# Key/value projection of a gated cross-attention block: scaled fp16 pairs in place of fp32r pairs and three bf16 parts

**Profile.** How to read it: one execution, slowest core, us unless ns; L and a number is a source line. 1 busy time by engine, 2 the same in 40 slices (tenths; PEclk the granted TensorE clock), 3 DMA queues, 4 the chain that set the end, 5 groups by cost and what they waited for, 6 DMA issues and landing times.

```text
span 2710.2 us, 49526 instructions
## 1 busy us (share of the span) xinstructions
PE 2588.1 (95%) x18370; PEld 1872.0 (69%) x18370; DVE 1658.9 (61%) x2808; ACT 1454.9 (54%) x3102; POOL 928.8 (34%) x865
## 2 busy tenths in 40 slices
PE   7998999999999999999999988875899999999999
PEld 6776888888888888888888877663455455554444
DVE  5665777777777787777777877775544444430000
ACT  3333888888788888878788766673211111110000
POOL 3552344545445444454544755665000000000000
PEclk9998999999999999999999999986999999999999
DMA  4226455555544546446454566757423333334441
GB/s 154 79 63 199 113 152 130 135 127 150 152 125 137 134 114 182 125 131 136 120 151 125 147 163 182 183 140 235 161 96 100 109 107 107 93 98 137 148 123 71
DMA packets 274321, 361.45 MB, mean 133 GB/s; under 512 B 113569, under 2 KB 222625, under 8 KB 269345
## 3 DMA queue, kind: packets, MB, share of 16 engines
q1 hardware_dynamic: 274080, 358.29, 47.0%
HBM read 252.17 MB, written 56.89 MB: 114 GB/s over the span
## 4 chain that ended last, share of the span: by engine, by line
issue 35%; POOL 31%; PE 30%; DMA 2%; DVE 1%; SPq 0%; POOLq 0%; ACT 0%; DVEq 0%
PE ps L1350 19%; POOL krs L607 13%; PE ps L1377 10%; POOL oinv L628 4%; POOL osum L623 3%; POOL kms L603 3%; POOL qrs L585 2%; POOL osum L626 2%; POOL oatt L633 1%; DMA stage<-x_normalised 1%; POOL oinv L630 1%; POOL qms L582 1%; DMA attention<-oatt 1%; POOL cn L655 0%; DMA wraw<-in_wffn 0%
## 5 line engine op out<-in xcount | busy, mean ns | idle before, releaser
L1255 PE MATMUL ps<-wkhi,chi 128*125 128x512 f32 x1536 | 671.3, 437 | 8.9 <-DVE wklo L910 5.0
L1255 PE MATMUL ps<-wkhi,clo 128*125 128x512 f32 x1536 | 610.3, 397 | 0.0
L1255 PE MATMUL ps<-wklo,chi 128*125 128x512 f32 x1536 | 609.6, 397 | 0.0
L1102 DVE TENSOR_TENSOR plo<-pf,phi 125x448 f16<-125x448 f32 x768 | 545.6, 711 | 88.4 <-ACT phi L822 86.9
L831 ACT ACTIVATE pf<-ps 125x448 f32<-125x448 f32 x768 | 418.9, 545 | 291.2 <-PE ps L1273 288.1
L1350 PE MATMUL ps<-xnTh,w12q 128*128 128x512 f16 (+1 forms) x1408 | 481.6, 356 | 3.8 <-ACT xnTh L847 3.8
L1350 PE MATMUL ps<-xnTl,w12q 128*128 128x512 f16 (+1 forms) x1408 | 480.8, 355 | 0.0
L822 ACT ACTIVATE phi<-pf 125x448 f16<-125x448 f32 x768 | 443.9, 578 | 5.3
L1297 PE MATMUL ps<-val,phi 125*128 125x97 bf16 x3072 | 337.1, 210 | 37.7 <-DVE plo L1102 37.5
L607 POOL TENSOR_TENSOR krs<-kms,mhalf 125x8 f32<-125x8 f32 x192 | 345.7, 1801 | 15.1 <-POOL kms L603 0.2
L1255 PEld LDWEIGHTS ps<-wkhi,clo 128*125 128x125 f32 x1536 | 287.1, 187 | 73.7
(11 more groups left out here) (95 smaller groups left out, 3302.6 us busy)
## 6 DMA issues: line engine op xcount, KB each, us to landing
craw<-in_ctx SPq DMA_DIRECT2D x193, 500.0 KB, 4.5
gbuf<-in_wffn SPq DMA_DIRECT2D x33, 1024.0 KB, 6.9
wraw<-in_wffn SPq DMA_DIRECT2D x66, 512.0 KB, 5.8
kst<-kpair SPq DMA_DIRECT2D x128, 250.0 KB, 7.3
hid<-hidden SPq DMA_DIRECT2D x7, 2816.0 KB, 12.5
hidden<-hh SPq DMA_DIRECT2D x66, 256.0 KB, 2.1
kst<-kpair SPq DMA_DIRECT2D x128, 125.0 KB, 2.5
qT<-q_pairs SPq DMA_DIRECT2D x256, 56.0 KB, 3.2
```

What stands on the lines that cost most here:

```text
L1102: dve.tensor_tensor(plo[0:KW, e % 6, :, :], pf[0:KW, e % 6, :].rearrange("p (t n) -> p t n", t=2), phi[0:KW, e % 6, :, :], ALU.subtract).t ...
L1255: mm = pe.matmul(bank(pt)[0:KW, :], a[:, pt, kc, :], w[:, kc, :], start=(kc == 0 and n == 0), stop=(kc == KC - 1 and n == 2))
```

**Starting point.**

| | before |
|---|---|
| median of three runs | 2710.05 us |
| the profiled execution | 2711.99 us, span 2710.2 us |
| TensorE (PE) busy | 2588.1 us, 95% |
| VectorE (DVE) busy | 1658.9 us, 61% |
| ScalarE (ACT) busy | 1454.9 us, 54% |
| GpSimd (POOL) busy | 928.8 us, 34% |
| mean granted clock of TensorE | 0.977 of full speed |

**Computes.**

```python
# x: (8, 224, 1024), ctx_2048: (8, 750, 1024), Wq, Wk, Wv: (1024, 1024), 32 heads of 32
def _L0_xattn_ref(x, context, Wq, Wk, Wv):
    q = x @ Wq.T
    kv = jnp.concatenate([context @ Wk.T, context @ Wv.T], axis=-1)
    kv = kv.reshape(b, m, NHEADS, HEAD_DIM, 2)
    k, v = kv[..., 0].transpose(0, 2, 1, 3), kv[..., 1].transpose(0, 2, 1, 3)
    q, k = _rmsnorm(q), _rmsnorm(k)          # over the 32 elements of a head, eps 1e-6
    attn = softmax(einsum('bhnd,bhmd->bhnm', q, k) * HEAD_DIM ** -0.5)
    return einsum('bhnm,bhmd->bhnd', attn, v) # heads side by side

x = x + tanh(g_xattn[0]) * _L0_xattn_ref(_layernorm(x), ctx_2048, Wq, Wk, Wv)
x = x + tanh(g_ffn[0]) * _L0_ffn_ref(_layernorm(x), w1, w2, w3)   # ternary weights, sigmoid(x1) * x2
```

**Modification.** Context, the K/V weights and V become pairs of fp16 numbers, each multiplied first by a power −1/2 of a sum of squares that the chip takes itself. V goes from three bf16 parts and a column of ones (97 columns a head) to two fp16 parts and the ones (65 columns). Context tiles in SBUF are padded with zeros from 125 to 128 columns. To have the scales, all 48 context tiles (500 KB each) are also streamed through SBUF in the first stage, four in each step, and ScalarE squares and sums them. The K/V weights have two buffers, and the next group is split one chunk at a time within the units instead of at a group's start. The scales are taken out again in the K normalisation's epsilon and in the attention output's factor.

```diff
-VW = 3 * DH + 1
+VW = 2 * DH + 1
...
-        wkhi = sb(ab, "wkhi", [P, KC, 512], F32R)
-        wklo = sb(ab, "wklo", [P, KC, 512], F32R)
+        wk0 = sb(ab, "wk0", [P, 2, KC, 512], F16)
...
+        wk1 = sb(ab, "wk1", [P, 2, KC, 512], F16)
+        wkp = (wk0, wk1)
...
+        chi = sb(ab, "chi", [P, 2, KC, P], F16)
+        clo = sb(ab, "clo", [P, 2, KC, P], F16)
...
-        val = sb(pb, "val", [P, 3, KT, HG, VW], BF16)
+        val = sb(pb, "val", [P, 3, KT, HG, VW], F16)
...
+            def load_stream(n):
+                wait(sp, cssq_ready, n - 3)
+                sp.dma_start(cstream[:, n % 4, :, :], ctx_d[n, :, :, :]).then_inc(stream_in[n % 4], 16)
...
+            def ctx_squares(n):
+
+                act.wait_ge(stream_in[n % 4], 16 * (n // 4 + 1))
+                wait(act, cssq_ready, n)
+                act.activation(cjunk[:, :, :], cstream[:, n % 4, :, :], ACT.Square,
+                               accum_out=cssq[:, n:n + 1]).then_inc(cssq_ready, 1)
...
+                    for n in stream_tiles(i, c):
+                        ctx_squares(n)
...
+            act.wait_ge(csc_ready, NC // CB)
             ctx_high(0, 0, 0, 16)
-
-            def group_b(g):
-                if not (isinstance(g, int) and g == 0):
-                    w_high(g)
...
-                act.activation(chi[:, par, :, :], craw[:, slot, :, :], ACT.Copy).then_inc(chi_ready, 1)
-
+                act.activation(chi[:, par, :, 0:KW], craw[:, slot, :, :], ACT.Copy,
+                               scale=csc[:, T % NC:T % NC + 1]).then_inc(chi_ready, 1)
...
                     if j == 3 and behind(k, t, 1):
-                        act.wait_ge(vres_ready, Tb + 1)
-                        act.activation(val[0:KW, vp, vt, :, 2 * DH:3 * DH], vres[0:KW, :, :], ACT.Copy
-                                       ).then_inc(v2_ready, 1)
...
+                    if projects(k) and (w_next(u)[1], r) in W_SPLIT:
+                        kc = W_SPLIT[w_next(u)[1], r]
+                        w_high(w_next(u)[0], range(kc, kc + 1))
...
-                dve.tensor_tensor(clo[:, par, :, :], craw[:, slot, :, :], chi[:, par, :, :].bitcast(F32),
-                                  ALU.subtract).then_inc(clo_ready, 1)
+                dve.scalar_tensor_tensor(out=clo[:, par, :, 0:KW], in0=craw[:, slot, :, :],
+                                         scalar=csc[:, T % NC:T % NC + 1], in1=chi[:, par, :, 0:KW],
+                                         op0=ALU.mult, op1=ALU.subtract).then_inc(clo_ready, 1)
...
-                        dve.tensor_tensor(vres[0:KW, :, :],
-                                          bank(pt)[0:KW, GC:2 * GC].rearrange("p (h d) -> p h d", d=DH),
-                                          val[0:KW, vp, vt, :, DH:2 * DH], ALU.subtract
-                                          ).then_inc(vres_ready, 1)
+                        dve.scalar_tensor_tensor(out=val[0:KW, vp, vt, :, 0:DH],
+                                                 in0=bank(pt)[0:KW, GC:2 * GC].rearrange("p (h d) -> p h d", d=DH),
+                                                 scalar=cvf[0:KW, Tb % NC:Tb % NC + 1],
+                                                 in1=val[0:KW, vp, vt, :, DH:2 * DH], op0=ALU.mult, op1=ALU.subtract
+                                                 ).then_inc(v3_ready, 1)
...
-                    if j == 3 and behind(k, t, 1):
-                        dve.wait_ge(v2_ready, Tb + 1)
-                        dve.tensor_tensor(val[0:KW, vp, vt, :, 0:DH], vres[0:KW, :, :],
-                                          val[0:KW, vp, vt, :, 2 * DH:3 * DH], ALU.subtract
-                                          ).then_inc(v3_ready, 1)
...
+                        if r == 0 and b == 0:
+                            pe.wait_ge(wklo_ready, KC * (g + 1))
                         for kc in (2 * j, 2 * j + 1):
...
-                            for n, (a, w) in enumerate(((chi, wkhi), (chi, wklo), (clo, wkhi))):
-                                mm = pe.matmul(bank(pt)[0:KW, :], a[:, pt, kc, :], w[:, kc, :],
+                            for n, (a, w) in enumerate(((chi, 0), (chi, 1), (clo, 0))):
+                                mm = pe.matmul(bank(pt)[:, :], a[:, pt, kc, :], wkp[g % 2][:, w, kc, :],
                                                start=(kc == 0 and n == 0), stop=(kc == KC - 1 and n == 2))
```

More of the change, by code:

```diff
@@ L26 @@
 NQ = 4 * KT
-VW = 3 * DH + 1
+VW = 2 * DH + 1
+NC = B * KT
+CB = 12
+WQ = 4
 SHIFT = 8
@@ L48 @@
 LN128 = 4.852030263919617
+SQ_MIN = 1e-24
+SQ_UNIT = 2.0 ** -30
+V_UNIT = 2.0 ** -15
 def wait(eng, sem, n):
@@ L89, in flamingo_kernel @@
         oatt = sb(top, "oatt", [P, 2, 2, HG, DH], F32)
+        cssq = sb(top, "cssq", [P, NC], F32)
+        cfr = sb(top, "cfr", [P, NC], F32)
+        csc = sb(top, "csc", [P, NC], F32)
+        cinv = sb(top, "cinv", [P, NC], F32)
+        ceps = sb(top, "ceps", [P, NC], F32)
+        cvf = sb(top, "cvf", [P, NC], F32)
+        cmin = sb(top, "cmin", [P, B], F32)
+        cmax = sb(top, "cmax", [P, B], F32)
+        wssq = sb(top, "wssq", [P, G, WQ], F32)
+        wsum = sb(top, "wsum", [P, G], F32)
+        wfr = sb(top, "wfr", [P, G], F32)
+        wsc = sb(top, "wsc", [P, G], F32)
+        winv = sb(top, "winv", [P, G], F32)
+        keps = sb(top, "keps", [P, G, NC], F32)
+        unsc = sb(top, "unsc", [P, G, B], F32)
         cst = sb(top, "cst", [LT, 2, 6], F32)
@@ L101, in flamingo_kernel @@
         ab = ExitStack()
-        wkhi = sb(ab, "wkhi", [P, KC, 512], F32R)
-        wklo = sb(ab, "wklo", [P, KC, 512], F32R)
+        wk0 = sb(ab, "wk0", [P, 2, KC, 512], F16)
+        stream_scope = ExitStack()
+        cstream = sb(stream_scope, "cstream", [P, 4, KC, KW], F32)
+        stream_scope.close()
+        wk1 = sb(ab, "wk1", [P, 2, KC, 512], F16)
+        wkp = (wk0, wk1)
         wkraw = sb(ab, "wkraw", [P, KC, 512], F32)
+        chi = sb(ab, "chi", [P, 2, KC, P], F16)
+        clo = sb(ab, "clo", [P, 2, KC, P], F16)
+        cjunk = sb(ab, "cjunk", [P, KC, KW], BF16)
+        wjunk = sb(ab, "wjunk", [P, 2, 512], BF16)
         pa = ExitStack()
@@ L203, in flamingo_kernel @@
         ctx_in = [sem(f"ctx_in{i}") for i in range(3)]
+        stream_in = [sem(f"stream_in{i}") for i in range(4)]
+        cssq_ready = sem("cssq_ready"); csum_ready = sem("csum_ready"); cfr_ready = sem("cfr_ready")
+        csc_ready = sem("csc_ready"); ctab_step = sem("ctab_step")
+        wssq_ready = sem("wssq_ready"); wsum_ready = sem("wsum_ready"); wfr_step = sem("wfr_step")
+        wsc_ready = sem("wsc_ready"); wtab_step = sem("wtab_step")
         q_in = [sem(f"q_in{i}") for i in range(2)]
@@ L291, in flamingo_kernel, with stream_tiles, chunk_at, w_next @@
         X_OUT = (range(0, 11), range(11, 13), range(13, 16), ())
+        def stream_tiles(i, c):
+            n = 4 * (i - 1) + 2 * c
+            return (n, n + 1) if 0 <= n < NC else ()
+        def chunk_at(i):
+            return CHUNK_STEPS.index(i) if i in CHUNK_STEPS else None
+        CHUNK_STEPS = (4, 7, 10, 13)
+        W_SUMS = {(2, 4): 0, (2, 16): 1, (3, 4): 2, (3, 16): 3}
+        W_SPLIT = {(5 + n // 3, 4 + 8 * (n % 3)): n for n in range(KC)}
+        def w_next(u):
+            g = u // B + 1
+            return (g, u % B) if g < G else (None, None)
         def phase_a_over(eng):
@@ L329, in step_a @@
                     sp.dma_start(xraw[:, par, :], x_d[i + 2, :, :]).then_inc(x_in[par], 16)
-                if not (isinstance(i, int) and i == 0):
-                    save_q(2 * i - 2, i - 1, 0)
-                    save_q(2 * i - 1, i - 1, 1)
+                for c in range(2):
+                    if i:
+                        save_q(2 * i - 2 + c, i - 1, c)
+                    for n in stream_tiles(i + 1, c):
+                        load_stream(n)
             def load_ctx(T, slot, idx):
@@ L562, in _ @@
             pool.memset(rmseps[:, :], DH * RMS_EPS).then_inc(consts_ready, 1)
+            pool.memset(chi[:, :, :, KW:P], 0.0).then_inc(consts_ready, 1)
+            pool.memset(clo[:, :, :, KW:P], 0.0).then_inc(consts_ready, 1)
             pool.wait_ge(pool_step, 2)
@@ L588, in _, with w_scale, ctx_scales @@
             x_rstd(1, 1)
+            def w_scale(g):
+                pool.wait_ge(wfr_step, 2 * g + 2)
+                pool.tensor_tensor(wsc[:, g:g + 1], wfr[:, g:g + 1], mhalf[:, 0:1], ALU.pow).then_inc(wsc_ready, 1)
+            def ctx_scales(n):
+                pool.wait_ge(cfr_ready, n + 1)
+                pool.tensor_tensor(csc[:, CB * n:CB * n + CB], cfr[:, CB * n:CB * n + CB], mhalf[:, 0:CB], ALU.pow
+                                   ).then_inc(csc_ready, 1)
             def step_a(i, par, last):
@@ L594, in step_a @@
                     x_rstd(i + 2, par)
+                if i == 4:
+                    w_scale(0)
+                if chunk_at(i) is not None:
+                    ctx_scales(chunk_at(i))
             tiles_of_x(pool, step_a)
@@ L601, in k_rstd @@
```

(143 more changed lines are left out.)

24 lines of the change are left out of this document (8 added, 16 removed).

**After the run.** The kernel now needs 6.0% less time.

The kernel after takes 2548.44 us (median of four runs, 2541.85 to 2550.3) against 2709.06 us before in the same comparison: ratio 0.9401, 95% interval 0.9383 to 0.942. That is 161 us less, inside the range of 2505 to 2625 and 17 us under the predicted 2565.

What follows compares the result with a forecast made beforehand. TensorE was taken to bound the attention units: 140 us from 28 units plus about 10 us from the last units, less 5 us for the first stage, gave 2710 − 145 = 2565 us, range 2505 to 2625.

Steps and rivals of the forecast that it cites:

- the other engines give some of it back: Attention units: VectorE and ScalarE, near 88% busy at 42 us, take some back; 5 us a unit counted from 6.
- the context tiles streamed in the first stage: First stage: squares of 48 tiles fit ScalarE's wait of 3.6 us a half step; transfers and scale chain may cost 5 us.
- the units that TensorE bounds: Attention units where TensorE is busy throughout: 5 us saved in each of 28 units, 140 us.
- the last units: From 1500 us on, where TensorE already idles 18 of 200 us: about 10 us saved in all.
- the slot's terms: Attention slot: projection 0.11 us, first projection matmul 0.07, value matmuls 0.08; together 0.26 us, a unit 6 us.
- the feed-forward layer's pace: Its fp16 matmuls pass at 0.19 us, scaled to 0.21 for 512 columns: 0.018 us saved six times a slot.
- The first projection matmul behind the short value matmuls: Start of a slot's projection: 0.31 us where the others take 0.23; some 0.07 us expected to go.
- The eight value matmuls: In each attention slot: 0.30 us before; a third fewer columns should give back 0.08 us.
- The mis-sized term: Attention units: push-back by VectorE and ScalarE, cutting the 6 us saved a unit to 5 us.
- the way to be slower: Context stream starves the first stage, ScalarE and VectorE hold units at the old pace: about 2750 us; chance of slower 0.04.

**Why the prediction was right.**

The prediction was that TensorE alone sets the pace of the attention units, that cheaper projection and value matmuls shorten each slot by 0.26 us, that the other engines give some of it back, and that the context tiles streamed in the first stage cost little; 2565 us was said, 2548 measured. The mechanism held. The sum came near partly because its misses cancel: the units that TensorE bounds gave 155.2 us where 140 was counted, the last units 3.3 where 10 was, the first stage gained 2.2 where a loss of 5 was, and 2.0 came off behind them.

**The main cause is the attention units, in which TensorE was busy all the time and got shorter work.** Over 26 of them, 1248.3 us became 1093.1 for the same units (10,341 and 10,348 matmuls on record). Fp16 operands for the projection alone, with every operation of the other engines kept, took 103.3 of these 155.2 us (2597.8 us in all, 112 less than before). Widening the value matmuls of the new kernel back to 97 and 65 columns cost 44.0 (2597.0 us in all). What remains, about 8 us, lies by the marks at the three changes from one group of heads to the next, where the new kernel's second weight buffer lets the split of the weights run ahead; that part was not tried alone. A unit with such a change took 50.6 us before where its neighbours took 48.2, and 47.1 against 44.2 with the fp16 projection alone, which still splits its weights there; after the change it takes no longer than the others.

**The sizes of the slot's terms held.** A 512-column matmul in fp32r follows after 0.232 us, in fp16 after 0.215: 0.017 us, where the feed-forward layer's pace had given 0.018. The first projection matmul behind the short value matmuls took 0.31 us and now takes no longer than the rest: 0.08 us, where 0.07 was said. The eight value matmuls went from 0.30 to 0.22 us, as said. The slot came to 1.71 us; the forecast 0.26 us off 1.96 makes 1.70.

**Of the gain at the first projection matmul, padding gives a part.** Without the three zero columns that pad context to 128, and with everything else of the change, the kernel took 2563.5 us, 15 more. The load that puts context into the array ahead of each matmul then takes 139 ns instead of 97, and the start of a slot 0.03 us more; the rest of the 0.08 us goes with the type. The Trainium skill ("TensorE: Matmul & The Clock Gate", Weight-path perf modes) says that a fast weight load is used where the operand has 128 columns and is not FP32; by that rule, the 125-column operand gets it in neither type. The trace agrees in direction, at 97 against 139 ns in fp16.

**The mis-sized term is what the other engines would give back.** About one microsecond a unit was taken off, because ScalarE and VectorE would be near 88% busy. They were at 91% and 85%, and gave back nothing: TensorE was busy for all 1093.1 us of the 26 units, and with one more copy and one more subtraction put back for each context tile, ScalarE at 94%, the time was 2545.3 us, not slower. How busy an engine is did not tell here whether it holds another; at what load these two would was not tried. This term is 0.8 us a unit (5.8 measured, 5 counted), some 20 us. The changes of group add about 8 us that the sum left out, though the trace before has most of them as waits of TensorE, for the low parts of the weights and of the keys (230 to 1480 us; us in total, times, longest):

```profile
PE ps L1255 <- DVE wklo L910: 5.0, 3, 1.7
PE ps L1310 <- DVE knat L1052: 1.1, 3, 0.4
```

**The last units gave 3 us, not 10.** The last six rounds of the unit loop took 328.1 us before (1478.5 to 1806.6 us) and 324.8 after (1321.1 to 1645.9), and 322 to 329 in the four other kernels tried, whatever the matmuls cost. They are bound by other things. In them TensorE waits for the key copies from the DMA and for VectorE's low parts of the probabilities. These are its waits (us in total, times, longest) from 1580 to 1760 us before, and below from 1420 to 1600 us after:

```profile
PE ps L1273 <- DMA kst<-kpair: 12.5, 3, 6.7
PE ps L1297 <- DVE plo L1102: 7.0, 5, 2.1
```

```profile
PE ps L1457 <- DVE plo L1247: 18.0, 6, 3.6
PE ps L1433 <- DMA kst<-kpair: 13.3, 3, 4.7
```

Shorter matmuls turn into longer waits there: TensorE's busy time in this stretch fell from 296 to 272 us, and the stretch hardly moved. Which of the feed-forward layer's normalisation, part of which is done within these last rounds, its loads or the key copies ends last was not tried.

**The streamed tiles cost nothing.** A cost of 5 us was counted for them, and a first stage starved by them was named as part of the way to be slower. The first projection matmul starts at 216.4 us after and at 218.0 before. The squares fell into ScalarE's wait for the normalised queries, as was said: its idle time ahead of the query copies in the first stage went from 99.6 to 46.8 us.

```profile
L790 ACT ACTIVATE cjunk<-cstream 128x1000 bf16<-128x1000 f32 x48 | 49.7, 1035 | 2.2
L803 ACT ACTIVATE qnat<-qhat 128x512 f16<-128x512 f32 x27 | 17.0, 629 | 46.8 <-DVE qhat L1058 46.8
```

These groups of ScalarE (after, 20 to 205 us) show that the squares themselves waited only 2.2 us in all for their 48 tiles. DMA had room: in the first 100 us it moved 239 GB/s, the last column of this stretch's line (after), where it had moved 129.

```profile
0.00:100.00 100.00, 83.13 (x429) 66.30 (x430) 57.89 (x87) 57.80 (x94) 47.83 (x53) 1.00 0.71 239
```

**What to carry to other kernels.**

Where TensorE is busy without a gap, read the distance between starts in the timeline, not the durations, and look apart at the matmul behind a run of short ones: there both the type and a padding to 128 columns counted here, 15 us for the padding alone. A term for "the other engines will push back" needs a wait in the trace to rest on; here ScalarE at 94% held nothing up. Such waits that the trace does show, as those at the changes of group, belong in the sum. Cut both traces at a mark that occurs once a unit before spreading a saving over all units: the last ones, bound elsewhere, took no part.

**What the runs showed of the hardware.**

A per-partition scale made ScalarE's copies slower by about 0.1 us. The groups of its operations in 700 to 900 us, before and then after, show 1031 and 402 ns becoming 1130 and 490; the third fence, of the kernel with context in fp16 but no scale, has 1031 ns again, so for context it is not the type:

```profile
L755 ACT ACTIVATE chi<-craw 128x1000 fp32r<-128x1000 f32 x25 | 25.8, 1031 | 0.0
...
L777 ACT ACTIVATE val<-ps 125x256 bf16<-125x256 f32 x25 | 10.1, 402 | 0.0
```

```profile
L847 ACT ACTIVATE chi<-craw,csc 128x1000 f16<-128x1000 f32 x29 | 32.8, 1130 | 0.0
L868 ACT ACTIVATE val<-ps,cvf 125x256 f16<-125x256 f32 x29 | 14.2, 490 | 0.0
```

```profile
L758 ACT ACTIVATE chi<-craw 128x1000 f16<-128x1000 f32 x27 | 27.8, 1031 | 0.0
```

With 193 context tiles and 192 tiles of V that is about 35 us more on ScalarE. The squares of context and weights, with the reading out of their sums, are 79 more (59 of them for context), and the scaled split of the weights 5. Against that, 192 copies of 0.42 us fell away (80 us), and copies of the narrower attention output took 13 us less: its busy time over the span grew by 26 us. The Trainium skill ("ScalarE: Activation LUTs", What ACT_TABLE_LOAD costs) puts an operand that is a pointer to one value a partition at about 93 ns; these rows agree, at 99 and 88 ns.

In the last units TensorE also ran slower for a time. After a wait of 3.58 us for low parts of the probabilities, and still after one of 4.06 us for the key copies, the timeline of TensorE after shows projection matmuls that start 0.4 us apart (two from 1475.09 to 1475.90, two from 1482.69 to 1483.50) instead of 0.215:

```profile
1474.32 0.20 PE L1457 MATMUL ps<-val,phi 125*128 125x65 f16 x1 [3.58 <-DVE plo L1247]
...
1475.09 1.01 PE L1415 MATMUL ps<-wk,chi 128*128 128x512 f16 x2 [0.38 <-DVE khat L1215]
...
1481.88 0.63 PE L1433 MATMUL ps<-qT,kst 128*125 128x224 f16 x2 [4.06 <-DMA kst<-kpair]
...
1482.69 1.01 PE L1415 MATMUL ps<-wk,chi 128*128 128x512 f16 x2
1483.50 0.63 PE L1415 MATMUL ps<-wk,clo 128*128 128x512 f16 x1
1483.92 1.06 PE L1415 MATMUL ps<-wk,chi 128*128 128x512 f16 x2
1484.78 0.49 PE L1415 MATMUL ps<-wk,clo 128*128 128x512 f16 x1
1485.10 0.36 PE L1433 MATMUL ps<-qT,kst 128*125 128x224 f16 x2
```

From 1475 to 1478 and from 1482.0 to 1484.8 us the granted clock (third column from the end) is 0.50, the lower of the two levels, 1.2 GHz; from 1485 on it is back at 2.4:

```profile
1475.00:1478.00 3.00, 2.72 (x6) 0.73 (x6) 3.00 (x6) 2.42 (x6) 0.00 (x0) 0.50 1.14 210
...
1482.00:1484.80 2.80, 2.80 (x16) 1.39 (x17) 0.66 (x1) 2.02 (x3) 0.00 (x0) 0.50 0.36 61
1485.00:1490.00 5.00, 5.00 (x51) 3.12 (x51) 4.12 (x6) 4.44 (x11) 2.13 (x1) 1.00 0.01 3
```

Over the last six rounds of the unit loop (1478.5 to 1806.6 us before, 1321.1 to 1645.9 after) the granted clock was 0.95 before and 0.90 after, while TensorE's idle time grew from 32 to 52 us. How much of the saving the lower clock took there is not shown.
